# A graph kernel without its eleventh gather pass: node rows are formed inside the message and self stages

**Profile.** The page is one execution under the profiler, slowest core; times in us unless marked ns, Lnnn a source line. Parts: engine busy times, 40 slices in busy tenths (PEclk is TensorE's granted clock), DMA queues, the critical chain, the costliest instruction groups (busy, mean ns, idle before and its releaser), DMA issues. The chain is left out here.

```text
span 8178.8 us, 73582 instructions
## 1 busy us (share of the span) xinstructions
PE 2713.3 (33%) x11024; PEld 1978.5 (24%) x11024; DVE 4021.2 (49%) x11951; ACT 1099.9 (13%) x2510; POOL 6046.1 (74%) x5912
## 2 busy tenths in 40 slices
PE   6643100000000000000000121489766666665698
PEld 1110000000000000000000111377655555555576
DVE  8866534333333433333333565477433333334588
ACT  0000000000000000000000000244322223222344
POOL 7777777777777777777777777774777787876676
PEclk9755555555555555555555555555655666565555
DMA  3323222222222222222222222343222222222333
GB/s 106 120 68 66 58 47 54 52 52 54 48 54 48 54 52 49 54 48 53 52 54 49 52 54 57 83 115 102 42 36 36 36 36 36 36 36 30 73 96 86
DMA packets 628665, 476.86 MB, mean 58 GB/s; under 512 B 362244, under 2 KB 501732, under 8 KB 628046
## 3 DMA queue, kind: packets, MB, share of 16 engines
q0 software_dynamic: 233648, 193.41, 16.8%
q1 hardware_dynamic: 386856, 249.27, 10.3%
q10 hardware_dynamic: 7990, 32.53, 1.2%
HBM read 280.19 MB, written 213.69 MB: 60 GB/s over the span
## 5 line engine op out<-in xcount | busy, mean ns | idle before, releaser
L640 POOL DMA_INDIRECT got<-run_sums,idx x3920 | 3779.6, 964 | 1228.0 <-issue 1206.8
L1043 DVE SCALAR_TENSOR_TENSOR sums<-sums,same,got 128x64 f32<-128x64 f32 x3920 | 1119.0, 285 | 529.3 <-DVE got L1115 174.9
L1113 DVE TENSOR_TENSOR got<-got,weight 128x256 f32<-128x256 f32 x882 | 375.3, 426 | 1879.6 <-DMA got<-run_sums,idx 1879.4
L1445 PE MATMUL ps<-sums,carry_sel 128*128 128x64 f32 x20 | 6.9, 448 | 3666.8 <-DVE sums L1043 3666.8
L1445 PEld LDWEIGHTS ps<-sums,carry_sel 128*128 128x128 f32 x20 | 5.0, 312 | 3669.8 <-DVE sums L1043 2154.6
L713 POOL DMA_INDIRECT aggr_src<-xw,m_add x392 | 656.0, 1673 | 179.3 <-issue 120.5
L1532 PEld LDWEIGHTS ps<-mean_h,xw 128*128 128x128 f32 x3136 | 603.3, 295 | 145.8 <-issue 145.8
L787 ACT ACTIVATE xw<-xw 128x1792 f32<-128x1792 f32 x14 | 23.5, 1682 | 4545.7 <-DMA xw<-xp 4545.7
L1532 PE MATMUL ps<-mean_h,xw 128*128 128x1 f32 x3136 | 611.9, 325 | 0.0
L700 POOL DMA_INDIRECT xw<-x,m_src x392 | 393.7, 1004 | 221.1 <-issue 118.6
L731 POOL DMA_INDIRECT xw<-msg_sums,e_idx x392 | 403.9, 1030 | 127.6 <-issue 123.0
(11 more groups left out here) (199 smaller groups left out, 5856.5 us busy)
## 6 DMA issues: line engine op xcount, KB each, us to landing
run_sums<-sums SPq DMA_DIRECT2D x980, 128.0 KB, 2.0
got<-run_sums,idx POOLq DMA_INDIRECT x3920, 2.6
xw<-x SPq DMA_DIRECT2D x98, 256.0 KB, 2.7
hot_src<-src_hi_rows ACTq DMA_DIRECT2D x28, 448.0 KB, 3.7
xw<-xp SPq DMA_DIRECT2D x14, 896.0 KB, 7.4
x<-sums SPq DMA_DIRECT2D x14, 896.0 KB, 4.5
aggr_src<-xw SPq DMA_DIRECT2D x49, 256.0 KB, 2.4
xw<-edge_attr SPq DMA_DIRECT2D x196, 64.0 KB, 2.3
```

The costliest lines, as they stand in the source:

```text
L640: pool.indirect_dma_start(got[b][:, t, :], None, table, OFF(ap=idx[b][:, t:t + 1], axis=0)).then_inc(gathered[b][t // CH], 16)
L1043: V.scalar_tensor_tensor(sums[b][:, t, :], prev, same[:, ds(g * U + t, 1)], got[b][:, t, :], ALU.mult, ALU.add).then_inc(scanned, 1)
L1113: V.tensor_tensor(rows_c, rows_c, bc(weight9[:, at], D), ALU.mult).then_inc(scaled, 1)
```

**Old kernel.**

| what | value |
|---|---|
| time, median of 3 runs | 8174.65 us (8173.63 to 8175.03) |
| profiled execution: its time / its span | 8180.51 / 8178.8 us |
| POOL busy over the span | 74% |
| DVE busy over the span | 49% |
| PE busy over the span | 33% |
| ACT busy over the span | 13% |
| gathers of running sums (passes 2 to 11) | 3920, mean 964 ns each |
| DVE multiply-add of 128x64, mean | 285 ns |
| DVE operation of 128x256, mean | 425 ns |

**Reference program.**

```python
# ten steps
h = x
for _ in range(10):
    msgs = h[src] * edge_weight[:, None]
    h = 0.9 * segment_sum(msgs, dst) + 0.1 * x
x1 = layernorm(x + h)

# one round of message passing
s = concat([src, dst]); r = concat([dst, src]); e = concat([edge_attr, edge_attr])
h_nodes = mlp(x1, self_layers)
messages = mlp(concat([x1[s], e]), msg_layers)        # two rows per edge
aggr = segment_sum(messages, r)
h2 = mlp(h_nodes + eps * h_nodes + aggr, node_layers)
out = layernorm(x1 + h2)
# mlp: layernorm(relu(x @ W + b)) * g + beta, layer by layer
# self and msg: widths 128, 64; node: 128, 64
```

**Modification.** The eleventh pass is gone. The tenth pass now stores only the last row of each run (times 0.9), zeros elsewhere (ACT masks it). The order of stages becomes message, self, node. The message stage goes through the columns backwards, gathers the tenth pass's rows for `src` and plain x for `dst`, rebuilds the total of each `dst` along the partition by a scan, and does the first layer norm on both rows of every edge. It stores totals and scanned messages side by side in one table of 128 numbers a row. The self stage gathers that table once per node, forms x1 by the layer norm, stores it, and keeps the message sums in node order. The node stage then only loads. The x rows of `src` that pass one gathers are kept in DRAM (`src_x`), and 0.1 x is written by DVE and not by ACT. The adding transfers lag one round more (7).

```diff
-ADD_LAG = 6
+ADD_LAG = 7
...
+    src_x = dram("src_x", [NP, D])
+    totals = dram("totals", [NP + P, 2 * D])
+    node_sums = dram("node_sums", [NP, D])
+    self_out = dram("self_out", [NP, D])
...
-        SELF = (0, ("self", "self"), NROUNDS)
-        MSG = (NS * NROUNDS, ("msg", "msg"), ROUNDS)
+        MSG = (0, ("msg", "msg"), ROUNDS)
+        SELF = (NS * ROUNDS, ("self", "self"), NROUNDS)
...
# POOL
-            for b in range(2):
-                gather_group(run_sums[LAST][:, :], K_STEPS, 0, b)
-            with pool.Fori(1, PAIRS) as i:
-                for b in range(2):
-                    pool.wait_ge(c_step, C_OPS * (2 * i + b - 2) + 1)
-                    gather_group(run_sums[LAST][:, :], K_STEPS, i, b)
...
-                        pool.indirect_dma_start(x_in[b][0][:, t, 0:D], None, x1[:, :],
+                        pool.indirect_dma_start(x_in[b][:, t, 0:D], None, run_sums[LAST][:, :],
                                                 OFF(ap=m_src[b][:, t:t + 1], axis=0)).then_inc(m_got[b], 16)
-                        pool.indirect_dma_start(x_in[b][1][:, t, 0:D], None, x1[:, :],
-                                                OFF(ap=m_dst[b][:, t:t + 1], axis=0)).then_inc(m_got[b], 16)
+                        pool.indirect_dma_start(x_in[b][:, Q + t, 0:D], None, xp[:, :],
+                                                OFF(ap=m_dst[b][:, t:t + 1], axis=0)).then_inc(m_got_dst[b], 16)
...
-            def node_gathers(r, b):
+            def self_gathers(r, b):
                 pool.wait_ge(e_idx_loaded[b], 8 * (r - b + 2))
                 if later(r, 2):
-                    pool.wait_ge(e_ready, r - 1)
+                    pool.wait_ge(ln_step, LN * (ROUNDS + r - 2) + 1)
+                    pool.wait_ge(sums_kept[b], 8 * (r - b))
                 passed()
                 for t in range(NS * Q):
-                    pool.indirect_dma_start(e_got[b][:, t, :], None, msg_sums[:, :],
+                    pool.indirect_dma_start(e_got[b][:, t, :], None, totals[:, :],
                                             OFF(ap=e_idx[b][:, t:t + 1], axis=0)).then_inc(e_gathered[b], 16)
...
# DVE: the layer norm by rows, in the message and in the self stage (512 numbers a partition)
+            def row_sums(at, rows_y):
+                dve.wait_ge(ln_step, LN * (at - 1) + 1)
+                V.tensor_reduce(y_mn, rows_y, AX.X, ALU.add).then_inc(ln_step, 1)
+
+            def row_centre(at, rows_y):
+                dve.wait_ge(ln_step, LN * (at - 1) + 2)
+                V.scalar_tensor_tensor(rows_y, bc(y_mn, D), -1.0 / D, rows_y, ALU.mult, ALU.add).then_inc(ln_step, 1)
+
+            def row_vars(at):
+                dve.wait_ge(ln_act, 2 * at - 1)
+                V.tensor_reduce(y_v, y_sq, AX.X, ALU.add).then_inc(ln_step, 1)
+
+            def row_scale(at, rows_y):
+                dve.wait_ge(ln_act, 2 * at)
+                V.reciprocal(y_rs, y_sd).then_inc(ln_step, 1)
+                dve.wait_ge(ln_step, LN * (at - 1) + 5)
+                V.tensor_tensor(rows_y, rows_y, bc(y_rs, D), ALU.mult).then_inc(ln_step, 1)
...
+            def run_total(r, b):
...
+                    for q in reversed(range(Q)):
...
+                            prev = m_tot[b][:, q + 1, :] if q < Q - 1 else m_tot[1 - b][:, 0, :]
+                            ins = V.scalar_tensor_tensor(m_tot[b][:, q, :], prev, same_next[:, at[q]],
+                                                         m_run[b][:, q, :], ALU.mult, ALU.add)
+                        ins.then_inc(tot_step, 1)
...
+                    V.scalar_tensor_tensor(x_in[b][:, 0:Q, 0:D], m_xs[b], 1.0 + ALPHA, x_in[b][:, 0:Q, 0:D], ALU.mult, ALU.add)
...
+                    V.scalar_tensor_tensor(x_in[b][:, Q:2 * Q, 0:D], x_in[b][:, Q:2 * Q, 0:D], 1.0 + ALPHA, m_tot[b],
+                                           ALU.mult, ALU.add).then_inc(ln_step, 1)
...
             def node_inputs(r, b):
                 if live(r, NROUNDS):
-                    dve.wait_ge(e_loaded[b], 8 * (r - b + 2))
-                    dve.wait_ge(e_gathered[b], 16 * Q * (r - b + 2))
+                    dve.wait_ge(e_loaded[b], 24 * (r - b + 2))
+                    V.tensor_tensor(e_sum[b], e_sum[b], e_agg[b], ALU.add).then_inc(e_step, 1)
...
-                    V.tensor_tensor(e_x[b], e_agg[b], e_got[b], ALU.add).then_inc(e_ready, 1)
+                    V.tensor_tensor(e_x[b], e_sum[b], e_self[b], ALU.add).then_inc(e_step, 1)
```

More of the change, by code:

```diff
@@ L113, in build_program @@
         first_row_t = sb("first_row_t", [P, T], i32)
+        first_of_t = sb("first_of_t", [P, T], i32)
+        tail_row = sb("tail_row", [P, 1], i32)
+        tail_tot = sb("tail_tot", [P, D])
+        tail_len = sb("tail_len", [P, 1])
+        fix_half = sb("fix_half", [P, 1], i32)
+        end_row = sb("end_row", [P, 1], i32)
+        head_sel = sb("head_sel", [P, P])
         in_row_f = sb("in_row_f", [P, T])
@@ L119, in build_program @@
         hot_hi = [sb(f"hot_hi{k}", [P, P], fp16) for k in range(4)]
-        hot_lo = [sb(f"hot_lo{k}", [P, T], fp16) for k in range(4)]
         src_hi_t = sb("src_hi_t", [P, 4, P], fp16)
-        hot_src = [sb(f"hot_src{b}", [P, LOOK * P], fp16) for b in range(2)]
         row_table = [sb(f"row_table{k}", [P, T], fp16) for k in range(2)]
         table_part = sb("table_part", [P, T], i32)
-        picked = [sb(f"picked{k}", [P, T], fp16) for k in range(4)]
+        late = sb("late", [P, 2 * U * D])
+        late16 = late[:, :].bitcast(fp16)
+        hot_src = [late16[:, b * LOOK * P:(b + 1) * LOOK * P] for b in range(2)]
+        hot_lo = [late16[:, 2 * LOOK * P + k * T:2 * LOOK * P + (k + 1) * T] for k in range(4)]
+        picked = [late16[:, 2 * LOOK * P + (4 + k) * T:2 * LOOK * P + (5 + k) * T] for k in range(4)]
+        ends = [late[:, b * U * D:(b + 1) * U * D].rearrange("p (u d) -> p u d", d=D) for b in range(2)]
+        assert 2 * LOOK * P + 8 * T <= 4 * U * D
         src_slot = [sb(f"src_slot{b}", [P, U]) for b in range(2)]
@@ L181, in carve @@
             return a
-        xrow = [carve(U, D) for _ in range(2)]
-        x_in = [[carve(Q, D + DE), carve(Q, D + DE)] for _ in range(2)]
+        x_in = [carve(NS * Q, D + DE) for _ in range(2)]
+        m_run, m_xs, m_tot = ([carve(Q, D) for _ in range(2)] for _ in range(3))
+        y_sq = carve(NS * Q, D)
+        y_mn, y_v, y_sd, y_rs = (carve(NS * Q) for _ in range(4))
         xt = [carve(Q * P) for _ in range(NS)]
@@ L194, in build_program @@
         dsum = [carve(Q, D) for _ in range(2)]
-        e_agg, e_got, e_x1, e_x, e_y, e_sq, e_out = ([carve(NS * Q, D) for _ in range(2)] for _ in range(7))
+        e_got = [carve(NS * Q, 2 * D) for _ in range(2)]
+        e_agg, e_sum, e_self, e_x1, e_x, e_y, e_sq, e_out = ([carve(NS * Q, D) for _ in range(2)] for _ in range(8))
         f_mn, f_v2, f_sd_t, f_rs_t = (carve(NS * Q) for _ in range(4))
@@ L227, in build_program @@
[L227 to L236, removed]
@@ new lines, in build_program @@
+        (const_pads, const_zeros, const_all, prep, first_ready, src_loaded, in_loaded, weights_loaded,
+         copied, eq_before_ps, before_done, before_kept, node_rows_written, scanned, carry_ps,
+         carry_ready, carry_added, hi_t_ready, hi_rows_written, hist_hot, hist_mm, look_loaded0,
+         look_loaded1, look_hot, look_mm, look_done, in_rows_ready, in_rows_written, masked, tail_got,
+         tot_step, t_done, xt_ready, h_done, ht_ready, msq_ready, v1_ready, v1c_ready, sq_ready, q_done,
+         sd_ready, rs_ready, scaled_u, u_ready, relu_ready, mean_sum, centred, usq_ready, var_ready,
+         sd2_ready, rs2_ready, normed, gained, out_ready, eq_ps, eq_ready, dsum_ps, dsum_ready, adds_done,
+         f_sq, f_sd, src_slot_ready, out_freed, passed_by, prep_ps, table_step, graph_step, weights_step,
+         scaled, ln_step, ln_act, f_row, f_norm, e_step, zeroed, x_copied) = [sem(n) for n in names]
@@ L317, in wait_old, with block, column, nodes @@
                 eng.wait_ge(signal, value)
[L319 to L335, removed]
+        M_TAIL, S_TAIL, N_TAIL = ADD_LAG, 5, 4
+        def block(r):
+            return ds(r * -Q + (T - Q), Q)
+        def column(r, q):
+            return ds(r * -Q + (T - Q + q), 1)
+        def nodes(r):
+            return ds(NS * Q * r, NS * Q)
         def bc(a, n):
@@ L358, in _ @@
             sp.wait_ge(first_ready, 2)
-            sp.dma_start(line(src_ids), src_t[:, :]).then_inc(ids_written, 16)
-            sp.dma_start(line(dst_ids), dst_t[:, 0:T]).then_inc(ids_written, 16)
-            sp.dma_start(line(src_vals), src_f[:, :]).then_inc(ids_written, 16)
+            sp.dma_start(line(src_ids), src_t[:, :]).then_inc(copied, 16)
+            sp.dma_start(line(dst_ids), dst_t[:, 0:T]).then_inc(copied, 16)
+            sp.dma_start(line(src_vals), src_f[:, :]).then_inc(copied, 16)
             sp.wait_ge(const_zeros, 1)
-            for t in (*run_sums, msg_sums, aggr_src):
+            for t in (*run_sums, aggr_src):
```

(257 more changed lines are left out.)

437 lines of the change are left out of this document (185 added, 252 removed).

**Effect.** Slower: a run takes 3.0% more time than it did.

The changed kernel takes 8423.01 us (8421.08 to 8425.66), the kernel before 8174.84 us beside it: a ratio of 1.0304, 95% interval 1.0286 to 1.0322. It is slower by 248 us; the forecast was 8172 us with a range up to 8275.

What follows compares the result with a forecast made beforehand. POOL's issue of indirect transfers was taken to set the pace where the change acts. The terms summed as 8175 - 625 + 585 + 35 + 4 = 8174 us; the prediction was 8172 us, range 8095 to 8275.

Steps and rivals of the forecast that it cites:

- the eleventh pass and the gap behind it: Before the message stage: the pass of 541 us plus the gap, about 625 us together, was forecast to go.
- the self stage costs 49 x 11.0 + 45 = 585 us: New self stage: takes over the node stage's 392 gathers at 11.0 us a round, plus 45 us after the last gather.
- the message stage grows by 35 us: Message stage: 15 us for slower gathers plus 20 us for one more round of lag, longer fill and carry.
- DVE's load, 12.6 us a round: Message stage: DVE rises from 7.7 to about 12.6 us a round, still fitting under POOL's 18.2 us.
- 15 us allowed for slower gathers: Message stage: an allowance of 15 us for gathers that run slower than before.
- 20 for the longer lag: Message stage: an allowance of 20 us for one more round of lag, the longer fill and the carry.
- the node stage hardly shortens without its gathers: Node stage: it loses its gathers, gains 34 us of DVE work, and goes from 571 to about 575 us.
- The 4 us of growth: Node stage: the 4 us added in the sum for its going from 571 to about 575 us.
- The strongest way to the slow side: Message stage: layer norm between gather and transpose makes a round 19.2 us instead of 18.2; 98 us more, 8270 us.
- The way to the fast side: Node stage: freed of POOL's 10.8 us a round, it runs at 10 us a round, giving about 8130 us.
- the sum of the forecast: Whole kernel: 8175 - 625 + 585 + 35 + 4 = 8174 us.

**Why the prediction was wrong.**

The main cause of the measured outcome is the place of one wait in SP's list. In the new self stage SP waits for the eight gathers of a round to land, so that it can store the message sums, and only then issues the list of indices for the next round. POOL stands still for about 7 us in every round: in one round read from the trace 1.9 us until the gathers have landed, 2.4 us until SP has issued three stores and comes to the list, 2.3 us (the median) until the list is there and 0.4 until POOL starts. A round takes 17.1 us (836 / 49) instead of the 10.8 of gathers issued back to back. With only the list issued ahead of that wait the changed kernel took 8157.55 us instead of 8423.01; with only the stores of x1 and of the self output moved ahead of it, 8352.61. With the wait added to the node stage of the kernel before, and nothing else, that kernel took 8483.21 us instead of 8176.33.

Step by step, what was forecast and what came:

- Forecast: the eleventh pass and the gap behind it go, 625 us. Right: 629 us by the starts in the trace.
- Forecast: the self stage costs 49 x 11.0 + 45 = 585 us. This is the step that failed; it took 880 us. The round was carried over from the node stage before, on the ground that it has the same eight gathers and near the same DVE work. Both are true: one gather still took 944 ns in the median, and DVE was busy for 420 us in the self stage beside 459 in the node stage before. What was not carried over is how far ahead SP issued: before, a list went out while POOL was still busy with the round ahead of it. Only the engines' work was added up, and SP's list, which is never busy, was not read for what it waits on between two lists of indices. With the list issued ahead, the round is 11.4 us and the stage 604 us (6979.7 to 7583.6), 19 us over the forecast; the gathers' mean was 1104 ns there, beside 1030 in the node stage before, which is 0.6 us a round.
- Forecast: the message stage grows by 35 us. It did not grow: 1888.8 us before, 1879.5 after. The estimate of DVE's load, 12.6 us a round, was near the measured 11.8, and as the stage kept its length, that load stayed hidden behind POOL's transfers. Neither the 15 us allowed for slower gathers nor the 20 for the longer lag was needed; the gathers for `src` had a median of 985 ns before and after.
- Forecast: the node stage hardly shortens without its gathers and goes from 571 to 575 us. Right: 571.5 and 574.4 us. DVE's busy time went up by the second addition, 459 to 489 us, and its waits for the gathered rows, 33 us after the first, made way for 10 us on a load. The 4 us of growth had been put down without a working.
- The strongest way to the slow side was named as the layer norm between gather and transpose, 98 us in the message stage. There it cost nothing that can be seen, although ACT and DVE pass it back and forth. The way to the fast side, a node stage of 10 us a round, did not come either: it stayed at 11.7 (574.4 / 49). The loss came from the stage next to it, by a mechanism that the forecast did not name.

With that one load moved, the design gains 0.24% (ratio 0.9976, 0.9966 to 0.9986), where the sum of the forecast gave no change. Little is to be had because the gathers are moved and not removed: the self stage issues the 392 that the node stage had, and the node stage, now without any, keeps its length. DVE is busy for 489 of its 575 us and waits for ACT for another 71, so DVE with its trips to ACT most likely sets the pace there; PE is busy for 486, and no run took the two apart.

The Trainium skill bears on the gap in two places. "DMA: Bandwidth & Descriptors", in the section "Anatomy of one DMA", which is about transfers issued from GpSimd, puts the fixed cost of one at about 2.0 us, most of it until the write is confirmed, however little is moved. The trace is of that order and above it: the gathers of 128 rows, 64 KB each, had a median of 2.8 us from issue to landing. The lists of indices, 4 KB each and issued by SP, had 2.3 us. What those times consist of is not seen here. The landing of the last gather, three issues and the landing of the list, one after the other, are the gap of 7 us. "Perfetto Trace Analysis", in the section "Identifying Performance Opportunities", says that a gap repeating through a stretch on the engine that should be saturated can mean too few buffers. Here the gap repeated 48 times, and it was not that: the two lists and the two row buffers stayed two, and an earlier issue alone closed it.

**What to carry to other kernels.**

An engine that only issues transfers has an order too, and a circle of waits through it can set a stage's pace, as here 17.1 us a round instead of 10.8. When a stage gets a new store that must wait for a gather, ask what stands behind it in the same list, and issue the next round's indices ahead of that wait. When a round's length is carried over from another stage, carry over with it how far ahead of the gathers the loads were issued, and look at a stage in which no engine is near full (here POOL 48%, DVE 50%, PE 56%) for such a circle.

**What was not expected of the hardware.**

- A gather of 128 rows took POOL 944 ns in the median with rows of 256 bytes (node stage before) and with rows of 512 bytes (self stage after).
- With the list issued ahead, the mean of those gathers rose from 1017 to 1104 ns while the median stayed at 945, and the longest grew from 1482 to 2055 ns. The window of these gathers ran at 134 GB/s, the same stage of the changed kernel as it was at 89. POOL's issue seems to be held up at times when transfers are dense; this was seen and not taken apart.
- The releaser shown for POOL's gap was DVE in 27 of 48 gaps of the changed kernel (178.5 + 7.7 us), and in 44 with the stores of x1 and self output moved ahead of SP's wait (237.2 + 5.4 us). In both it was the list of indices: issued earlier, and nothing else moved, it closed the gap. The operation named ends at about the time when the list lands, and where POOL waits for several signals the profile can name the wrong one of two that close together.
